# Up products in three passes of split fp32r operands, with the weights split during the warping, in a one-core decoder layer

## The chip, the cores and the metric

The kernel runs on one core of one Trainium2 chip. The metric is the device time of one execution in microseconds. Before the change it is 320.55 us, the median of 3 runs (320.29 to 320.7). A core has a matrix engine (TensorE, PE in the profile, its weight loads PEld), a vector engine (VectorE, DVE), a scalar engine (ScalarE, ACT), a general engine (GpSimd, POOL), and SyncE (SP), which here only issues DMAs. Each engine runs its own instructions in order and waits for the others through semaphores.

## The reference, cut to what matters

There are 64 sequences of 64 tokens, 128 wide, all in fp32.

```python
x = x + gated_scan(layernorm(x))                  # stage 1
x = x + align(ctx, layernorm(x))                  # stage 2: dynamic time warping, 64 pairs of 64 x 64
x = x + ffn(layernorm(x))                         # stage 3: shared expert + 1 of 7 experts per token

def _swiglu(h, w1, w2, w3):
    return jax.nn.silu(h @ w1.T) * (h @ w3.T) @ w2.T
# ffn: I = 352 hidden columns, E = 7 experts
shared_out = _swiglu(x, sw1, sw2, sw3)
probs = sigmoid(clip(x @ router_w.T + routing_bias, -50, 50));  p, sel = top_k(probs, 1)
for e in range(E):
    y = _swiglu(xf, ew1[e], ew2[e], ew3[e])
    switched = switched + where(sel == e, p, 0)[:, None] * y
return 0.5 / total_weight * shared_out + switched / total_weight      # total_weight = 0.5 + p
```

The two products with `w1` and `w3` are the up products; the one with `w2` is the down product.

## The kernel before, in words

The 4096 tokens are 32 tiles of 128 rows, or 8 chunks of 4 tiles (`CT`, width `CW` = 512).

Stage 1 (`chunk`, L285) is a software pipeline over the 8 chunks and ends with the distances of all sequence pairs, which go through DRAM into `near`. The first 20 us of it also start the loads of all weights (`w13_sb`, the up weights of the seven experts and the shared one, 8 x 704 columns, and `w2_sb`).

Stage 2 is the warping. ScalarE takes square roots (L497, L498) in four blocks of rows. VectorE then walks 32 rows, forward and backward halves on different partitions (L539 to L548). After rows 16, 28 and 32 ScalarE makes the gates (`gates`, L510) for the block of rows that is complete, and three rows later VectorE needs them in `spread` (L524). Then VectorE walks back over 31 steps (L583), in which TensorE gets 16 products of ones (`keep_busy`, L578) that nobody reads. TensorE is otherwise idle here.

Stage 3, first part: turns 0 to 9 (the loop at L911) align, normalise and turn the chunks (`align` L677, `normed` L696, `turned` L703, `keep_turned` L709), compute the router's products (`logits` L717), route (`route`), and put rows into the experts' table in DRAM (`put_rows` L789, an indirect DMA by GpSimd for each tile). Between these stand the steps of the generator `shared()`, which compute the shared expert: `up(c, k)` makes two products of 512 tokens for a third of the hidden columns (L810, L812) in a ring of four PSUM banks, ScalarE takes silu (L814), VectorE multiplies (L822), `down_all` (L798) and `finish_x3` (L841) end the chunk. All of it is issued in program order; nothing is scheduled but by that order and the semaphores.

Stage 3, second part: 38 tiles of 128 rows that are sorted by expert (`sp_tiles`, `pe_tiles`, `act_tiles`, `dve_tiles`, `pool_tiles`). SP loads a tile's rows into one of `XB` = 8 buffers of `xs` (L994); the load waits until the output of the tile 8 before has landed (`s_o`, L992). TensorE turns the rows (L1003), VectorE copies them from PSUM (`xsT`, L1064), TensorE makes the two up products of 352 columns with the expert's weights (L1015, L1016), ScalarE silu (L1052), VectorE the product (L1073), TensorE turns it (L1041), ScalarE copies it (L1057, L1058), TensorE makes the down product (L1031), VectorE scales (L1082), and GpSimd adds the rows to the output with an indirect DMA (L1089). In one iteration `s` TensorE does the up products of tile s, turns the rows of tile s+2, makes the down product of tile s-2, and turns the hidden values of tile s-1, in that order.

Of the kernel before, what the change touches and what calls it, by code (L numbers as in the profile page):

```python
# [53 lines left out]
def program(nc, x, ctx, ctxT, w_gT, w_v, b_in, w_sT, b_s, w_oT, b_o, router, r_bias, w13, w2, out):  # L54
    pe, dve, act, pool, sp = nc.tensor, nc.vector, nc.scalar, nc.gpsimd, nc.sync
    stack = ExitStack()
    with stack:
# [3 lines left out]
        def sb(name, shape, dt=F32, at=stack):  # L61
            return at.enter_context(nc.sbuf_tensor(name, shape, dt))
# [16 lines left out]
        w13_sb = sb("w13_sb", [P, NE + 1, 2 * HID])  # L79
# [58 lines left out]
        near = sb("near", [P, HT2, T])  # L138
        dd = sb("dd", [P, HT2, T])
# [36 lines left out]
        with ExitStack() as st:  # L176
# [28 lines left out]
            d2 = sb("d2", [P, 2, CT, T], at=st)  # L205
# [258 lines left out]
        loan = sb("loan", [P, NT, D])  # L464

        with ExitStack() as st:
# [15 lines left out]

            fetch_table(ACT.Sqrt)
# [20 lines left out]
            m_nl, m_up, m_gate, m_stop, m_dF = ({} for _ in range(5))  # L504

# [29 lines left out]
            for i in range(HT2 + 2):  # L535
# [94 lines left out]
        mk = sb("mk", [P, 2, CT, P])  # L630
        xT = sb("xT", [P, TOK])
        pay = sb("pay", [P, NT, ROW])
# [6 lines left out]
        xsT = sb("xsT", [P, 2, P])  # L639
# [161 lines left out]
        def up(c, k):  # L801

            j, kw = c * KC + k, KW[k]
            xc = xT[:, c * CW:(c + 1) * CW]
# [7 lines left out]
            m_u = pe_done(pe.matmul(RING[u][0:kw, :], w13_sb[:, SH, wu], xc, start=True, stop=True))  # L812
# [36 lines left out]
        def shared():  # L849

            last, m_y = None, None
            for c in range(NC):
# [10 lines left out]
                multiply(c, 1, *last)  # L863
                if c:
# [46 lines left out]
        for turn in range(NC + 2):  # L911
# [44 lines left out]
        while next(expert, "end") != "end":  # L956
# [4 lines left out]
        s_x, s_xT, s_a, s_u, s_g, s_h, s_t, s_hT, s_y, s_ys = (sem("tile_" + n) for n in  # L961
            ("x", "xT", "a", "u", "silu", "h", "turned", "hT", "y", "y_out"))
# [4 lines left out]
        w13_flat = w13_sb[:, :, :].rearrange("p e h -> p (e h)")  # L967
# [28 lines left out]
        def pe_tiles():  # L996
# [11 lines left out]
            for s in range(NS + 2):  # L1008
                i, j, k = s % 2, (s + 1) % 2, s % 4
                if s < NS:  # L1010
# [4 lines left out]
                    pe.matmul(A[i][:, 0:HID], xsT[:, i, :], w13_flat[:, bass.ds(base, HID)], start=True, stop=True).then_inc(s_a, 1)  # L1015
                    pe.matmul(U[i][:, 0:HID], xsT[:, i, :], w13_flat[:, bass.ds(base + HID, HID)], start=True, stop=True).then_inc(s_u, 1)  # L1016
# [27 lines left out]
        def act_tiles():  # L1044

            for s in range(NS + 1):
                i, j = s % 2, (s + 1) % 2
                if s < NS:
# [3 lines left out]
                    act.activation(g[:, i, 0:HID], A[i][:, 0:HID], ACT.Silu).then_inc(s_g, 1)  # L1052
                if s >= 1:
# [6 lines left out]
        def dve_tiles():  # L1060

            def copy_x(s):
                dve.wait_ge(s_x, s + 1)
                dve.tensor_copy(xsT[:, s % 2, :], X[s % 2]).then_inc(s_xT, 1)  # L1064

            for s in range(2):
                copy_x(s)
            for s in range(NS + 2):
# [7 lines left out]
                if s + 2 < NS:  # L1076
                    copy_x(s + 2)
# [15 lines left out]
        after(pe, m_ek, *m_w13.values(), *m_w2.values(), *(free[("ring", i)] for i in range(NR)), free[("h", 0)], free[("h", 1)])  # L1093
# [43 lines left out]
```

## Time and profile before

| | before |
|---|---|
| median of 3 runs | 320.55 us (320.29 to 320.7) |
| profiled execution, its own time | 317.82 us |
| its span in the trace | 316.6 us |
| PE busy | 234.5 us (74%) |
| DVE busy | 199.0 us (63%) |
| POOL busy | 154.8 us (49%) |
| ACT busy | 135.5 us (43%) |
| mean granted clock of TensorE | 0.927 |

The profile is of one execution. Busy shares are averages over stages with different limits: stage 1 ends at about 82 us, stage 2 at about 130 us, the first part of stage 3 at about 222 us. Matmuls are pipelined, so what one costs is the distance from its start to the next one's start and not its duration.

### The profile page before, as it was taken

How to read it: one execution, taken by the hardware profiler on the slowest of the kernel's cores; microseconds unless marked ns; L12 is line 12 of the kernel's file. 1: busy time of each engine (PE TensorE's matmuls, PEld its weight loads, DVE VectorE, ACT ScalarE, POOL GpSimd, SP SyncE). 2: the span in 40 equal slices, each digit the busy share in tenths (PEclk: the TensorE clock that was granted, in tenths of full speed). 3: DMA queues.
4: the chain of work that ended last, by engine and by line, in shares of the span. 5: the costliest groups of instructions: out<-in, count | busy, mean ns of one | idle time of the engine just before them, and what ended most of it. 6: DMA issues, size and time to landing. Idle time of an engine off the chain costs nothing.

```text
span 316.6 us, 5408 instructions
## 1 busy us (share of the span) xinstructions
PE 234.5 (74%) x1337; PEld 169.9 (54%) x1337; DVE 199.0 (63%) x819; ACT 135.5 (43%) x374; POOL 154.8 (49%) x229
## 2 busy tenths in 40 slices
PE   1086598987200004869999999998899999999993
PEld 1033366776200001437757666667578787878782
DVE  0479999883079998877787756673544454444441
ACT  1467558655261120478654422220344434343441
POOL 7166777566300000033147777270067676767676
PEclk9999979999955555999999999999999999999998
DMA  7999402121400000000012122072333434434440
GB/s 205 315 333 394 156 3 51 33 66 39 110 5 0 0 2 1 0 1 1 2 42 67 46 84 87 21 174 76 77 35 55 57 56 53 67 48 64 52 42 3
DMA packets 35661, 23.12 MB, mean 73 GB/s; under 512 B 8384, under 2 KB 32960, under 8 KB 35520
## 3 DMA queue, kind: packets, MB, share of 16 engines
q1 hardware_dynamic: 27720, 18.15, 20.7%
q0 software_dynamic: 6496, 4.24, 9.5%
q10 hardware_dynamic: 1416, 0.40, 0.6%
q8 instruction: 12, 0.20, 0.3%
q14 instruction: 17, 0.14, 0.1%
HBM read 14.53 MB, written 8.50 MB: 73 GB/s over the span
## 4 chain that ended last, share of the span: by engine, by line
PE 26%; POOL 19%; issue 9%; DVE 2%; DMA 1%; ACT 1%; SPq 0%; POOLq 0%; ACTq 0%; DVEq 0%
POOL out L1089 18%; PE bank L810 6%; PE bank L812 6%; PE bank L798 6%; PE bank L677 2%; PE bank L717 2%; DMA xs<-routed 1%; PE bank L703 1%; PE bank L1015 1%; PE bank L1016 1%; DVE bn L161 1%; DVE xr L684 0%; PE bank L578 0%; ACT pay L696 0%; DVE xr L841 0%
## 5 line engine op out<-in xcount | busy, mean ns | idle before, releaser
L1089 POOL DMA_INDIRECT out<-loan,xs x38 | 58.8, 1547 | 42.4 <-DVE loan L1082 39.2
L170 POOL TENSOR_TENSOR rstds<-ve,half 128x4 f32<-128x4 f32 x24 | 27.7, 1155 | 42.5 <-DVE ve L168 37.7
L1073 DVE TENSOR_TENSOR loan<-bank,loan 128x352 f32<-128x352 f32 x38 | 19.9, 524 | 36.5 <-PE bank L1016 36.5
L789 POOL DMA_INDIRECT routed<-pay,pos_i x32 | 31.6, 987 | 16.3 <-ACT loan L814 5.9
L1057 ACT COPY h_ffn<-bank 128x256 f32<-128x256 f32 x38 | 14.1, 372 | 46.3 <-PE bank L1041 46.3
L1031 PE MATMUL bank<-w_sb,h_ffn 128*128 (+1 forms) x228 | 31.9, 276 | 1.4 <-ACT h_ffn L1058 1.4
L1031 PEld LDWEIGHTS bank<-w_sb,h_ffn 128*128 128x128 f32 (+1 forms) x228 | 28.6, 191 | 7.6 <-issue 7.2
L814 ACT ACTIVATE loan<-bank 128x512 f32<-128x512 f32 (+1 forms) x24 | 14.2, 594 | 38.3 <-PE bank L810 33.4
L1015 PE MATMUL bank<-w_sb,xsT 128*128 x76 | 28.9, 462 | 0.0
L1016 PE MATMUL bank<-w_sb,xsT 128*128 x76 | 28.7, 459 | 0.0
L798 PEld LDWEIGHTS bank<-w_sb,h_ffn 128*128 128x128 f32 (+1 forms) x192 | 22.6, 191 | 5.0 <-DVE h_ffn L822 1.9
L810 PE MATMUL bank<-xT,w_sb 128*128 128x512 f32 (+1 forms) x48 | 25.3, 608 | 0.0
L812 PE MATMUL bank<-xT,w_sb 128*128 128x512 f32 (+1 forms) x48 | 24.6, 593 | 0.0
L558 PE MATMUL bank<-R,swap 128*128 128x65 f32 x2 | 0.7, 434 | 31.5 <-DVE yu L548 31.5
L798 PE MATMUL bank<-w_sb,h_ffn 128*128 128x128 f32 (+1 forms) x192 | 22.8, 275 | 0.8 <-DVE h_ffn L822 0.8
L644 POOL IOTA pay<- 128x32 int32 x1 | 0.3, 263 | 46.6 <-PE bank L578 46.6
L1052 ACT ACTIVATE loan<-bank 128x352 f32<-128x352 f32 x38 | 17.6, 463 | 9.7 <-PE bank L1015 7.5
L161 DVE BATCH_NORM_STATS2 bn<-xr 128x6 f32<-128x128 f32 x96 | 20.9, 280 | 0.5
L1016 PEld LDWEIGHTS bank<-w_sb,xsT 128*128 128x128 f32 x76 | 14.5, 190 | 8.0
L1041 PE MATMUL bank<-ident,loan 128*128 128x128 f32 (+1 forms) x114 | 18.8, 273 | 0.0
L578 PE MATMUL bank<-warm 128*128 128x512 bf16 x36 | 10.5, 443 | 9.8 <-DVE junk L583 9.8
L822 DVE TENSOR_TENSOR h_ffn<-bank,loan 128x512 f32<-128x512 f32 (+1 forms) x24 | 16.4, 687 | 2.0 <-PE bank L774 0.7
(209 smaller groups left out, 546.9 us busy)
## 6 DMA issues: line engine op xcount, KB each, us to landing
w_sb<-in_w SPq DMA_DIRECT2D x8, 352.0 KB, 7.6
xs<-routed SPq DMA_DIRECT2D x38, 65.0 KB, 2.2
xr<-in_x SPq DMA_DIRECT2D x8, 256.0 KB, 5.8
cn<-in_ctx SPq DMA_DIRECT2D x8, 256.0 KB, 6.2
cT<-in_ctxT SPq DMA_DIRECT2D x8, 256.0 KB, 6.0
out<-xr SPq DMA_DIRECT2D x8, 256.0 KB, 2.5
w_sb<-in_w SPq DMA_DIRECT2D x8, 192.0 KB, 9.3
dist<-d SPq DMA_DIRECT2D x7, 128.0 KB, 2.0
```

Of the source, the lines that this page charges most:

```text
L161: marks = [dve_done(dve.bn_stats(bn[:, g, t, :], xr[:, c * CT + t, :])) for t in range(CT)]
L170: return pool_done(pool.tensor_tensor(rstds[:, k, s], ve[:, k, s], half[:, s], ALU.pow))
L789: pool.indirect_dma_start(routed, bass.IndirectOffsetOnAxis(ap=pos_i[:, n:n + 1], axis=0), pay[:, n, :], None, bounds_check=TABLE - 1).the ...
L798: ins = pe.matmul(o, hk, w, start=(k == 0), stop=(k == KC - 1), skip_group_check=True)
L810: m_a = pe_done(pe.matmul(RING[a][0:kw, :], w13_sb[:, SH, wa], xc, start=True, stop=True))
L812: m_u = pe_done(pe.matmul(RING[u][0:kw, :], w13_sb[:, SH, wu], xc, start=True, stop=True))
L1015: pe.matmul(A[i][:, 0:HID], xsT[:, i, :], w13_flat[:, bass.ds(base, HID)], start=True, stop=True).then_inc(s_a, 1)
L1016: pe.matmul(U[i][:, 0:HID], xsT[:, i, :], w13_flat[:, bass.ds(base + HID, HID)], start=True, stop=True).then_inc(s_u, 1)
L1031: m = pe.matmul(Y[i][:, 0:D], h[0:KW[q], i, q, 0:P], w2_flat[0:KW[q], bass.ds(base + q * D, D)], start=(q == 0), stop=(q == KC - 1), skip_ ...
L1041: m = pe.transpose(HT[j][0:KW[q], q * P:(q + 1) * P], g[:, j, q * P:q * P + KW[q]], ident[:, :])
L1073: dve.tensor_tensor(g[:, i, 0:HID], U[i][:, 0:HID], g[:, i, 0:HID], ALU.mult).then_inc(s_h, 1)
L1089: pool.indirect_dma_start(out_rows, bass.IndirectOffsetOnAxis(ap=xs[:, s % XB, ROW - 1:ROW].bitcast(U32), axis=0), y[:, s % 4, :], None, b ...
```

## The change

The up products are computed from operands that are split in two: a high part, which is the fp32 value cast to fp32r, and a low part, the exact rest. `three()` makes each product as high x high, high x low and low x high, three fp32r matmuls into one bank instead of one fp32 matmul. The router, the down products and the transposes stay as they are.

The weights are split during stage 2, in 11 pieces of 512 columns: ScalarE casts the raw piece to `w13_hi`, TensorE makes identity x raw (fp32) minus identity x high (fp32r) in a PSUM bank, and ScalarE casts that to `w13_lo`. Seven pieces stand in the forward walk at rows 4 to 17, four in the first steps of the walk back. The rows of a chunk are split by `split_rows` (ScalarE casts, VectorE subtracts), the rows of a tile by `high_x` on ScalarE and `low_x` on VectorE, in the place of VectorE's one copy. Some buffers move to the right side of SBUF, and `xT_hi`, `xT_lo` take the room of the raw weights.

```diff
+            def high_part(k):
+                e = (k * CW) // (2 * HID), ((k + 1) * CW - 1) // (2 * HID)
+                a = slice(k * CW, (k + 1) * CW)
+                after(act, *(m_w13[i] for i in e))
+                weights["hi", k] = act_done(act.copy(hi_flat[:, a], raw_flat[:, a]))
+                o = LOW[k % len(LOW)]
+                after(pe, *(m_w13[i] for i in e), weights.get(("lo", k - len(LOW))))
+                pe_done(pe.matmul(o[:, :], ident[:, :], raw_flat[:, a], start=True, stop=False))
+                pe.wait_ge(*weights["hi", k])
+                weights["rest", k] = pe_done(pe.matmul(o[:, :], minus_r[:, :], hi_flat[:, a], start=False, stop=True))
+            def low_part(k):
+                act.wait_ge(*weights["rest", k])
+                weights["lo", k] = act_done(act.copy(lo_flat[:, k * CW:(k + 1) * CW], LOW[k % len(LOW)][:, :]))
+            def split_weights(k, odd_step, end):
+                if odd_step and 0 <= k - 1 < splits and ("lo", k - 1) not in weights:
+                    low_part(k - 1)
+                elif not odd_step and k < end:
+                    high_part(k)
...
+                if 4 <= i < 18:
+                    split_weights((i - 4) // 2, i % 2, 7)
                 if i in gates_at:
                     gates(gates_at[i])
...
+                step = HT2 - 1 - i
+                split_weights(7 + step // 2, step % 2, splits)
...
+        def split_rows(c):
+            a = slice(c * CW, (c + 1) * CW)
+            act.wait_ge(*old("xT", c))
+            m = act_done(act.copy(xT_hi[:, a], xT[:, a]))
+            dve.wait_ge(*m)
+            mark("split", c, dve_done(dve.tensor_tensor(xT_lo[:, a], xT[:, a], xT_hi[:, a].bitcast(F32), ALU.subtract)))
+        def three(o, left, right):
+            (a_hi, a_lo), (b_hi, b_lo) = left, right
+            pe.matmul(o, a_hi, b_hi, start=True, stop=False, skip_group_check=True)
+            pe.matmul(o, a_hi, b_lo, start=False, stop=False, skip_group_check=True)
+            return pe.matmul(o, a_lo, b_hi, start=False, stop=True, skip_group_check=True)
...
-            pe.wait_ge(*old("xT", c))
-            after(pe, m_w13[SH], free.get(("ring", a)))
-            m_a = pe_done(pe.matmul(RING[a][0:kw, :], w13_sb[:, SH, wa], xc, start=True, stop=True))
+            pe.wait_ge(*old("split", c))
+            after(pe, free.get(("ring", a)))
+            m_a = pe_done(three(RING[a][0:kw, :], (w13_hi[:, SH, wa], w13_lo[:, SH, wa]), xc))
...
                 last, m_up = m_up, up(c, 2)
                 multiply(c, 1, *last)
+                if c + 1 < NC:
+                    split_rows(c + 1)
                 if c:
                     finish_x3(c - 1, m_y)
...
+                if turn == 1:
+                    split_rows(0)
...
-                    pe.matmul(A[i][:, 0:HID], xsT[:, i, :], w13_flat[:, bass.ds(base, HID)], start=True, stop=True).then_inc(s_a, 1)
-                    pe.matmul(U[i][:, 0:HID], xsT[:, i, :], w13_flat[:, bass.ds(base + HID, HID)], start=True, stop=True).then_inc(s_u, 1)
+                    left = xs_hi[:, i, :], xs_lo[:, i, :]
+                    three(A[i][:, 0:HID], left, (hi_flat[:, bass.ds(base, HID)], lo_flat[:, bass.ds(base, HID)])).then_inc(s_a, 1)
+                    three(U[i][:, 0:HID], left, (hi_flat[:, bass.ds(base + HID, HID)], lo_flat[:, bass.ds(base + HID, HID)])).then_inc(s_u, 1)
...
+            def high_x(s):
+                act.wait_ge(s_x, s + 1)
+                act.copy(xs_hi[:, s % 2, :], X[s % 2]).then_inc(s_xh, 1)
...
+                if s + 2 < NS:
+                    act.wait_ge(s_u, s + 1)
+                    if s >= 2:
+                        act.wait_ge(s_y, s - 1)
+                    high_x(s + 2)
...
-            def copy_x(s):
-                dve.wait_ge(s_x, s + 1)
-                dve.tensor_copy(xsT[:, s % 2, :], X[s % 2]).then_inc(s_xT, 1)
+            def low_x(s):
+                dve.wait_ge(s_xh, s + 1)
+                dve.tensor_tensor(xs_lo[:, s % 2, :], X[s % 2], xs_hi[:, s % 2, :].bitcast(F32), ALU.subtract).then_inc(s_xT, 1)
```

The order of the instructions moves in three places. The first is ScalarE in stage 2, between the last square root and the first gates. Before, the gates follow at once (L498 is the square root, L510 the gates, `nl` what VectorE's forward walk leaves for them):

```order
L497 ACTIVATE dd<-near 64x1152
L498 ACTIVATE dd<-near 64x1152
L510 ACTIVATE gate<-nl 128x16x64
L510 ACTIVATE gate<-nl 128x12x64
L510 ACTIVATE gate<-nl 128x4x64
```

Now seven high parts (`w_hi`, L520) and five low parts (`w_lo`, L530) stand between them; the gates are L546:

```order
L503 ACTIVATE dd<-near 64x1152
L520 CAST w_hi<-w_sb 128x512 x2
L530 CAST w_lo<-bank 128x512
L520 CAST w_hi<-w_sb 128x512
L530 CAST w_lo<-bank 128x512
L520 CAST w_hi<-w_sb 128x512
L530 CAST w_lo<-bank 128x512
L520 CAST w_hi<-w_sb 128x512
L530 CAST w_lo<-bank 128x512
L520 CAST w_hi<-w_sb 128x512
L530 CAST w_lo<-bank 128x512
L520 CAST w_hi<-w_sb 128x512
```

```order
L546 ACTIVATE gate<-nl 128x16x64
L530 CAST w_lo<-bank 128x512
L546 ACTIVATE gate<-nl 128x12x64
L546 ACTIVATE gate<-nl 128x4x64
L520 CAST w_hi<-w_sb 128x512
```

So the gates of the first block moved behind twelve casts, and the rest of the splitting behind the last gates.

The second place is ScalarE at the end of a chunk of the shared expert. `loan` is the silu's output, 96x512 the chunk's last third. Before:

```order
L814 ACTIVATE loan<-bank 128x512 x2
L814 ACTIVATE loan<-bank 96x512
L814 ACTIVATE loan<-bank 128x512 x2
L814 ACTIVATE loan<-bank 96x512
L1052 ACTIVATE loan<-bank 128x352 x2
```

Now the cast of the next chunk's rows stands behind the silu of the last third:

```order
L873 ACTIVATE loan<-bank 128x512 x2
L873 ACTIVATE loan<-bank 96x512
L759 CAST xT_hi<-xT 128x512
L873 ACTIVATE loan<-bank 128x512 x2
L873 ACTIVATE loan<-bank 96x512
```

On VectorE the subtraction stands behind the product of the second third (L881) and ahead of the sum of the chunk before (L900):

```order
L881 TENSOR_TENSOR h_ffn<-bank,loan 128x512
L761 TENSOR_TENSOR xT_lo<-xT,xT_hi 128x512
L900 SCALAR_TENSOR_TENSOR xr<-bank,w_sh,xr 128x128 x4
L881 TENSOR_TENSOR h_ffn<-bank,loan 96x512
```

So a cast by ScalarE and a subtraction by VectorE now stand between the last silu of a chunk and the next chunk's first product.

The third place is an iteration over the experts' tiles. ScalarE before (silu, then the two copies of the turned hidden values):

```order
L1052 ACTIVATE loan<-bank 128x352
L1057 COPY h_ffn<-bank 128x2x128
L1058 COPY h_ffn<-bank 96x128
L1052 ACTIVATE loan<-bank 128x352
L1057 COPY h_ffn<-bank 128x2x128
```

ScalarE now has the cast of the rows of tile s+2 between them:

```order
L1121 ACTIVATE loan<-bank 128x352
L1111 CAST xs_hi<-bank 128x128
L1131 COPY h_ffn<-bank 128x2x128
L1132 COPY h_ffn<-bank 96x128
L1121 ACTIVATE loan<-bank 128x352
L1111 CAST xs_hi<-bank 128x128
```

So VectorE's `xs_lo`, which stands where its copy stood, ahead of the scaling of tile s-2, now follows an instruction of ScalarE that follows the down product.

## Rows read from the trace of the kernel before

**Rows 1.** Windows: its us; PE, PEld, DVE, ACT, POOL busy (instructions); PEclk; DMA share; GB/s

```profile
85.90:122.80 36.90, 0.66 (x2) 0.50 (x2) 32.53 (x175) 9.72 (x15) 0.00 (x0) 0.50 0.03 8
122.90:126.70 3.80, 3.80 (x9) 1.29 (x10) 3.41 (x24) 0.00 (x0) 0.00 (x0) 0.50 0.00 0
126.80:314.00 187.20, 177.09 (x1019) 128.72 (x1017) 106.96 (x392) 78.63 (x214) 100.74 (x95) 1.00 0.28 51
...
157.70:190.00 32.30, 30.88 (x175) 21.28 (x174) 22.21 (x98) 13.64 (x31) 21.40 (x27) 1.00 0.19 58
```

**Rows 2.** Timeline of one tile: start, us, engine, line, tiles, count, [idle <-releaser]

```profile
263.19 0.76 PE L1015 MATMUL bank<-w_sb,xsT 128*128 x2
...
264.37 0.27 PE L1003 MATMUL bank<-ident,xs 128*128 128x128 f32 x1
264.48 0.83 PE L1031 MATMUL bank<-w_sb,h_ffn 128*128 x6
...
265.48 0.76 PE L1015 MATMUL bank<-w_sb,xsT 128*128 x2
...
265.56 0.34 DVE L1082 TENSOR_SCALAR loan<-bank,xs 128x128 f32<-128x128 f32 x1
```

**Rows 3.** Timelines: tile 21's output and the next load into its buffer

```profile
277.03 0.34 DVE L1082 TENSOR_SCALAR loan<-bank,xs 128x128 f32<-128x128 f32 x1
...
278.15 1.54 POOL L1089 DMA_INDIRECT out<-loan,xs  x1 [0.75 <-DVE loan L1082]
...
282.01 0.33 SPq L994 DMA_DIRECT2D xs<-routed  x1
...
285.02 0.27 PE L1003 MATMUL bank<-ident,xs 128*128 128x128 f32 x1
```

**Rows 4.** L1089 and L994 by line: microseconds from issue to landing

```profile
DMA to landing us min/median/max: 2.7/3.4/4.2
...
DMA to landing us min/median/max: 1.8/2.2/3.8
```

**Rows 5.** GpSimd's timeline, last indirect DMA

```profile
313.79 1.55 POOL L1089 DMA_INDIRECT out<-loan,xs  x1 [0.42 <-issue]
```

**Rows 6.** TensorE's timeline in stage 1, fp32r passes (L327, L374, L375) among fp32

```profile
47.04 0.27 PE L363 MATMUL bank<-ident,halves 128*128 128x128 f32 x1
47.07 0.48 PE L327 MATMUL bank<-bo,one_r 128*128 128x512 f32 x1
47.39 0.41 PE L330 MATMUL bank<-w_o,h 128*128 128x128 f32 x2
...
63.13 0.44 PE L373 MATMUL bank<-sT,cT 128*128 128x128 f32 x2
63.32 0.31 PE L374 MATMUL bank<-normT,pick_r 128*128 128x128 f32 x1
...
63.57 0.44 PE L373 MATMUL bank<-sT,cT 128*128 128x128 f32 x2
```

**Rows 7.** Shared expert: timelines of TensorE and ScalarE, one piece of a chunk

```profile
216.02 1.02 PE L810 MATMUL bank<-xT,w_sb 128*96 128x512 f32 x2
216.88 1.02 PE L812 MATMUL bank<-xT,w_sb 128*96 128x512 f32 x2
...
217.08 0.59 ACT L814 ACTIVATE loan<-bank 96x512 f32<-96x512 f32 x1 [3.80 <-PE bank L810]
```

**Rows 8.** ScalarE's fp32r cast of 128x1024 (L257), and VectorE's 128x512 sum, by line

```profile
L257 ACT CAST pick_r<-pick x1: 1039/1039/1039, 11.2 to 11.2; 128x1024 fp32r<-128x1024 f32 x1
...
L684 DVE TENSOR_TENSOR xr<-bank,xr 128x512 f32<-128x512 f32 x8 | 5.5, 690 | 7.3 <-PE bank L677 7.2
```

**Rows 9.** Stage 2, timelines of ScalarE and VectorE around the first gates

```profile
92.63 1.16 ACT L498 ACTIVATE dd<-near 64x1152 f32<-64x1152 f32 x1
99.01 1.06 ACT L510 ACTIVATE gate<-nl 128x1024 bf16<-128x1024 bf16 x1 [5.22 <-DVE nl L543]
...
101.59 2.32 DVE L524 TENSOR_TENSOR_SCAN F<-gate,stop 128x1040 bf16<-128x1040 bf16 x1
```

More of the change, by code:

```diff
@@ L78, in program @@
         xr = sb("xr", [P, NT, D])
-        w13_sb = sb("w13_sb", [P, NE + 1, 2 * HID])
+        early = ExitStack()
+        w13_sb = sb("w13_sb", [P, NE + 1, 2 * HID], at=early, side="right")
+        minus_r = sb("minus_r", [P, P], F32R)
         w2_sb = sb("w2_sb", [P, NE + 1, KC, D])
@@ L137, in program @@
         RR = 4
-        near = sb("near", [P, HT2, T])
-        dd = sb("dd", [P, HT2, T])
+        near = sb("near", [P, HT2, T], at=early, side="right")
+        dd = sb("dd", [P, HT2, T], at=early, side="right")
         R = sb("R", [P, RR, T + 1])
@@ L464, in program @@
         loan = sb("loan", [P, NT, D])
+        w13_hi = sb("w13_hi", [P, NE + 1, 2 * HID], F32R)
+        w13_lo = sb("w13_lo", [P, NE + 1, 2 * HID], F32R)
         with ExitStack() as st:
@@ L504, in program @@
             m_nl, m_up, m_gate, m_stop, m_dF = ({} for _ in range(5))
+            hi_flat, lo_flat = (w[:, :, :].rearrange("p e h -> p (e h)") for w in (w13_hi, w13_lo))
+            raw_flat = w13_sb[:, :, :].rearrange("p e h -> p (e h)")
+            LOW = [bank[k] for k in (2, 3, 4, 6, 7)]
+            weights = {}
+            def high_part(k):
[11 more added lines that the diff above has]
+                weights["lo", k] = act_done(act.copy(lo_flat[:, k * CW:(k + 1) * CW], LOW[k % len(LOW)][:, :]))
+            splits = (NE + 1) * 2 * HID // CW
+            def split_weights(k, odd_step, end):
[3 more added lines that the diff above has]
+                    high_part(k)
             def gates(k):
@@ L630, in program @@
         mk = sb("mk", [P, 2, CT, P])
+        early.close()
         xT = sb("xT", [P, TOK])
+        xT_hi = sb("xT_hi", [P, TOK], F32R, side="right")
+        xT_lo = sb("xT_lo", [P, TOK], F32R, side="right")
         pay = sb("pay", [P, NT, ROW])
@@ L638, in program @@
         h = sb("h_ffn", [P, 2, KC, CW])
-        xsT = sb("xsT", [P, 2, P])
+        xs_hi = sb("xs_hi", [P, 2, P], F32R)
+        xs_lo = sb("xs_lo", [P, 2, P], F32R)
         s_put, s_x3 = sem("s_put"), sem("x3_out")
@@ L803, in up @@
             j, kw = c * KC + k, KW[k]
-            xc = xT[:, c * CW:(c + 1) * CW]
+            xc = [x[:, c * CW:(c + 1) * CW] for x in (xT_hi, xT_lo)]
             a, u = (2 * j) % NR, (2 * j + 1) % NR
@@ L807, in up @@
             wu = slice(HID + k * P, HID + k * P + kw)
-            pe.wait_ge(*old("xT", c))
-            after(pe, m_w13[SH], free.get(("ring", a)))
-            m_a = pe_done(pe.matmul(RING[a][0:kw, :], w13_sb[:, SH, wa], xc, start=True, stop=True))
+            pe.wait_ge(*old("split", c))
+            after(pe, free.get(("ring", a)))
+            m_a = pe_done(three(RING[a][0:kw, :], (w13_hi[:, SH, wa], w13_lo[:, SH, wa]), xc))
             after(pe, free.get(("ring", u)))
-            m_u = pe_done(pe.matmul(RING[u][0:kw, :], w13_sb[:, SH, wu], xc, start=True, stop=True))
+            m_u = pe_done(three(RING[u][0:kw, :], (w13_hi[:, SH, wu], w13_lo[:, SH, wu]), xc))
             after(act, m_a, free.get(("g", j % 2)))
@@ L960, in program @@
         A, U, Y, HT = (bank[3], bank[0]), (bank[4], bank[5]), (bank[7], bank[1]), (bank[6], bank[2])
-        s_x, s_xT, s_a, s_u, s_g, s_h, s_t, s_hT, s_y, s_ys = (sem("tile_" + n) for n in
-            ("x", "xT", "a", "u", "silu", "h", "turned", "hT", "y", "y_out"))
+        s_x, s_xh, s_xT, s_a, s_u, s_g, s_h, s_t, s_hT, s_y, s_ys = (sem("tile_" + n) for n in
+            ("x", "x_hi", "x_lo", "a", "u", "silu", "h", "turned", "hT", "y", "y_out"))
         s_xi = [sem(f"tile_in{k}") for k in range(XB)]
@@ L1044, in act_tiles @@
         def act_tiles():
+            def high_x(s):
+                act.wait_ge(s_x, s + 1)
+                act.copy(xs_hi[:, s % 2, :], X[s % 2]).then_inc(s_xh, 1)
+            for s in range(2):
+                high_x(s)
             for s in range(NS + 1):
@@ L1076, in dve_tiles @@
                 if s + 2 < NS:
-                    copy_x(s + 2)
+                    low_x(s + 2)
                 if s >= 2:
@@ L1091, in pool_tiles @@
                                           compute_op=ALU.add).then_inc(s_o[s % 4], 16)
-        after(pe, m_ek, *m_w13.values(), *m_w2.values(), *(free[("ring", i)] for i in range(NR)), free[("h", 0)], free[("h", 1)])
+        after(pe, m_ek, *m_w2.values(), *(free[("ring", i)] for i in range(NR)), free[("h", 0)], free[("h", 1)])
         after(act, free[("h", 0)], free[("h", 1)], free[("g", 0)], free[("g", 1)])
```

10 lines of the change are left out of this document (5 added, 5 removed).

## The prediction
> **What bounds the kernel now.** I read the busy table first and then the windows. TensorE is busy 74% of the span, but not evenly. In stage 2 the walks of VectorE are the path: VectorE works 32.53 of 36.90 us and TensorE 0.66, at the low clock [rows 1]. From 126.8 us to the end TensorE is busy 177 of 187 us at the full clock, so there its instruction stream is the path until a wait shows otherwise [rows 1].
>
> The timeline of one expert tile says how. TensorE starts tile after tile 2.29 us apart (263.19 to 265.48), with no idle time noted: 1.18 for the two up products, 0.11 for turning the rows, 1.00 for the down product (0.67) and the turning of the hidden values (0.33) [rows 2]. One up product is two fp32 passes of 352 columns and takes 0.59; a pass 0.295. GpSimd follows VectorE's L1082 by 0.78 (277.37 to 278.15) and works 1.54; its idle 0.75 is named as a wait for VectorE [rows 3]. The chain of waits is drawn through GpSimd, but that is TensorE's pace passed on: the last indirect DMA starts 0.42 after the one before it, so GpSimd alone can go at 1.97 [rows 5]. In the shared expert a product is 0.86 (216.02 to 216.88) [rows 7], and 48 of them stand in TensorE's stream.
>
> **What an fp32r pass costs.** L327 is one fp32r pass of 512 columns. The 128-column pass before it starts at 47.04 and takes 0.11, so L327 runs from about 47.15, and the next starts at 47.39: 0.24, against 0.43 for an fp32 pass of 512 columns [rows 6, 7]. Part of that is the change of type; alone one column a cycle at 2.4 GHz is 0.213. I take 0.216. Seen the worst way (from its own start) it is 0.32. The four passes of 128 columns L373 (two), L374, L375 take 0.44, 0.11 each, so with 128 columns fp32r gains nothing, and 0.11 is also a bound for a weight load; a pass of 352 columns at 0.147 covers it [rows 6].
> So three fp32r passes of 512 columns are 0.65 where two fp32 ones were 0.86, and three of 352 are 0.44 to 0.47 where two were 0.59.
> A weight load fits under the pass before it in these rows. The Trainium skill, "TensorE: Matmul & The Clock Gate", section "Part 3: Packing small matmuls — row/col tiling", says that LDWEIGHTS overlaps with a running matmul only if they use different row groups, which these do not. It speaks against a change that makes 2 loads a product into 3. The trace disagrees: 352 columns at two cycles each are 0.293, and the passes are 0.295 apart. By that rule a product would be 3 x (0.147 + 0.107) = 0.76; it is a rival below.
>
> **Stage 2, the splitting.** Eleven pieces: a cast by ScalarE, two fp32 passes and one fp32r pass by TensorE, a cast from PSUM. All but the part before the first gates is hidden: TensorE and ScalarE are idle for most of the 36.90 us [rows 1]. The first gates are wanted: L510 runs at 99.01 to 100.07, and L524 on VectorE starts at 101.59, so there is 1.5 us of slack [rows 9]. Now seven high and five low casts stand ahead of them, from 93.79 (end of L498). A high cast is 0.6 (half of 1.04, and some fixed part) [rows 8], a low one like L814's read of a bank, 0.55 [rows 7]. Alone: 7 x 0.6 + 5 x 0.55 = 7.0, gates end at 93.8 + 7.0 + 1.1 = 101.9, 0.3 late. But each low part waits for TensorE, which is at the low clock: a piece is 2 x 0.85 + 0.43 = 2.13 there and 1.08 at the full one. The clock rose at about 126.75, 3.9 us after L578 began at 122.89 (0.50 until then, 1.00 after) [rows 1]. If it rises as long after the casts begin, at about 98.4, then low parts 0 to 4 can be cast at 95.1, 97.2, 99.0, 100.1 and 101.2, the seventh high part ends at 102.3 and the gates at 103.4: 1.9 late, behind which all of VectorE's walk waits. If it never rises, the fifth rest is ready at 103.6 and the gates end at 105.9, 4.3 late. I take +1.9 (0 to 4.3). The four later pieces stand behind the last gates and are done about 5 us before ScalarE is next wanted. They also raise TensorE's clock sooner, which gains nothing, since the end of VectorE's walk is what is waited for.
>
> **Stage 3, shared expert.** 48 products x 0.21 = -10.1 us of TensorE. Against it stands a new wait: the first product of chunk c+1 needs `xT_lo`, which needs `xT_hi`, which ScalarE makes behind the silu of the last third. From the start of L810's successor: the product 0.65, silu begins 0.20 after it (217.08 is 1.06 after 216.02, of which 0.86 are the product) [rows 7], silu 0.5, cast 0.6, subtraction 0.69 (as L684 [rows 8]), handovers 0.1: 2.7. TensorE is done with both products after 1.3. The wait is 1.4. Between turns 2 and 9 something lies in between: aligning, 8 passes, or turning and logits, 12 passes, at 0.11 each [rows 6], so 0.4 or 0.2 are left at chunks 1 to 4, together 1.2. At chunks 5, 6 and 7 nothing does: 3 x 1.4 = 4.2. Chunk 0 waits for cast and subtraction after L709: 1.0. Sum +6.4. VectorE is busy 22.21 of 32.30 us in the routing turns [rows 1] and now also waits in order for ScalarE's cast, with the finishing of the chunk before and the next sum of the alignment behind it: +1.0 (0 to 4.4, the waits at chunks 1 to 4 in full and more). GpSimd's 32 row puts are not reached by this: they end some 4 us before the last shared sum. Stage 3, first part: -10.1 + 6.4 + 1.0 = -2.7 (-8 to +1).
>
> **Stage 3, expert tiles.** The entry is one ScalarE cast later: +0.35. Then TensorE's tile is 2.29 - 2 x (0.59 - 0.455) = 2.02, about 0.27 less. Inside the iteration the extra cast fits: ScalarE has about 1.7 us of work and VectorE 1.2. But the buffers of `xs` form a ring. A load waits for the landing of the output 8 tiles before. From L1082's end at 277.37: 0.78 to GpSimd, 3.86 until SP issues the load at 282.01, and the rows turned at 285.02, which on that tile was TensorE's own pace [rows 3]; with the median landings 3.4 and 2.2 and SP's handover it is 0.78 + 3.4 + 0.15 + 2.2 = 6.55 [rows 4]. Before that lie four iterations and the way from the turning in the fourth one to L1082's end: 265.90 - 264.37 = 1.53 [rows 2], now 0.34 more, since VectorE waits for ScalarE's cast: 1.87. Eight iterations must hold all of it: 8P = 4P + 1.87 + 6.55 + 0.05, so P = 2.12. Before, the same sum was 2.03, hidden below 2.29; now it is above TensorE's 2.02. Landings scatter (2.7 to 4.2, 1.8 to 3.8 [rows 4]), and TensorE's order passes late ones on; I take P = 2.15 to 2.16. So 33 tiles x 0.14 = 4.5, the first four iterations, whose loads need no wait, 4 x 0.27 = 1.1, and the last two 0.6: -6.2. GpSimd's 1.97 is below that.
>
> **Sum.** +1.9 - 2.7 + 0.35 - 6.2 = -6.65. The profiled execution took 317.82 (its span is 316.6 and 1.2 lie around it), so 311.2; the median of the runs is 2.7 above the profiled one, so 313.9 us for the median.
>
> **Rivals.**
> 1. The ring doesn't bind (loads come sooner than the medians say). Then the tiles run at 2.02: 37 x 0.27 + 0.6 = -10.6 instead of -6.2, 309.5. For it: before, the load was back in time on each tile; against it: the sum above.
> 2. All of TensorE's savings reach the end: -10.1 - 10.6 from 320.55, 299.9. Against it: the cast and subtraction at each chunk stand in the order of instructions.
> 3. Slower: the ring's round trip grows, because outputs and loads share the DMA queues and now come 6% oftener. If output to landed load takes 7.5 instead of 6.55, P = 2.35 and the tiles lose 33 x 0.055 = 1.8 instead of winning 6.2: 321.9. The other terms sum to -0.45, so it decides from P = 2.31 on, a round trip of 7.3. For it: one landing of 4.2 and one of 3.8 would do it; against it: DMA share 0.28.
> 4. No change: TensorE stays at the low clock through the splitting (+2.4 on my term) and VectorE's in-order wait costs the full 4.4 at chunks 1 to 4: 320.7.
> 5. Slower by much: weight loads are not covered with fp32r. 48 x 0.10 + 37 x 0.34 more than before, and the waits: about 347. The four 0.11 passes speak against it. That fp32r gives nothing by itself is in this case too.
>
> **Chances.** Forecast 0.53; rival 1 0.17; rival 2 0.05; rival 3 0.11; rival 4 0.11; rival 5 0.03. The forecast's own range is 311 to 317.5 (term by term: splitting 0 to 4.3, VectorE's waits, P 2.10 to 2.22). For 8 in 10 the range goes to rival 1 and to rival 4: 307.5 to 320.7. A measurement of this kernel can tell 0.2%, 0.6 us. Faster is the forecast, rivals 1 and 2 and a third of rival 4: 0.79; same 0.05 of rival 4 and the edge of rival 3; slower the rest, 0.16.
>
> **What would show it.** The starts of three passes of L766 to L768 with 352 columns 0.15 apart, with 512 columns 0.22. L524's successor waits for ScalarE's gates, about 2 us. TensorE idle ahead of the first product of chunks 5, 6 and 7, 1.4 us each, released by VectorE's `xT_lo`. In the tiles TensorE idle ahead of the turning of rows, released by the DMA into `xs`, 0.1 to 0.2 a tile on average from the ninth tile on, and VectorE's L1082 0.3 later after the down product than now. The prediction is wrong if the tile period is 2.02 or above 2.25, if the chunks show no wait, or if TensorE runs its passes no faster.

## The result: 1.6% slower, and the profile after

The changed kernel takes 325.58 us (median of 24 runs, 320.9 to 327.63); the kernel before took 318.7 us in the same session (24 runs, 316.01 to 320.7). The ratio is 1.0164, 95% interval 1.0128 to 1.02. Ten of the changed kernel's 24 runs lie above 325.7 us and count as slow; the ratio is taken from the other 14, whose median is 324.4 us, and the profiled execution below (325.79 us) is just over that line. The prediction was faster, 313.9 us, with 320.7 as its upper end: it was wrong in sign.

The profiled execution took 325.79 us, its span is 324.6. The page of the profile after, busy times and the granted clock in 40 slices:

```profile
PE 246.0 (76%) x1494; PEld 198.5 (61%) x1494; DVE 202.9 (63%) x827; ACT 160.0 (49%) x443; POOL 156.0 (48%) x229
PEclk9999979999759559979989899999999999999999
```

TensorE is busy 11.5 us longer than before, although each product is cheaper, and its clock now dips in the stretch from 130 us on, where it was steady. Three milestones split the 7.96 us by which the span grew. The end of stage 2 (VectorE's last write of `reach`) went from 130.07 to 132.06: +1.99. From there to the last shared row (`finish_x3` of chunk 7) it was 92.83 us and is 101.54: +8.71. From the first turning of rows in the tiles (which starts about 0.4 us ahead of the last shared row) to the end it was 94.2 and is 91.4: -2.8. The windows of the kernel after between these milestones (columns as in [rows 1]):

```profile
132.06:233.60 101.54, 85.54 (x521) 70.04 (x519) 67.16 (x270) 45.16 (x109) 44.19 (x56) 0.95 0.17 48
233.17:324.55 91.38, 83.61 (x608) 78.31 (x608) 41.43 (x116) 45.89 (x152) 58.81 (x38) 1.00 0.39 52
```

and the first of them in the kernel before:

```profile
130.07:222.90 92.83, 85.94 (x472) 58.02 (x470) 63.44 (x264) 40.79 (x100) 43.01 (x56) 1.00 0.18 51
```

So stage 2 is as predicted (+1.9), the tiles win half of what was predicted, and the shared expert turns a forecast of -2.7 into +8.7. There TensorE's busy time did not fall (85.94 to 85.54), and its idle time (the window less the busy time) rose from 6.9 to 16.0 us.

**The passes.** Timeline of TensorE, kernel after, a third of a chunk in the shared expert, then one of a tile (start, us, as in [rows 2]):

```profile
207.52 0.48 PE L766 MATMUL bank<-xT_hi,w_hi 128*96 128x512 f32 x1
207.83 0.39 PE L767 MATMUL bank<-xT_lo,w_hi 128*96 128x512 f32 x1
208.06 0.40 PE L768 MATMUL bank<-xT_hi,w_lo 128*96 128x512 f32 x1
...
210.37 0.50 PE L766 MATMUL bank<-xT_hi,w_hi 128*128 128x512 f32 x1 [1.14 <-DVE xT_lo L761]
...
249.79 0.41 PE L766 MATMUL bank<-w_hi,xs_hi 128*128 x1
250.03 0.32 PE L767 MATMUL bank<-w_lo,xs_hi 128*128 x1
250.19 0.32 PE L768 MATMUL bank<-w_hi,xs_lo 128*128 x1
```

The passes are 0.233 us apart with 512 columns and 0.16 with 352. (The first fp32r pass behind an fp32 one takes 0.31 to the next start, but itself starts 0.03 us behind the fp32 pass and not 0.11.) A product is 0.70 instead of 0.86, and 0.48 instead of 0.59. The weight loads are covered here too (TensorE runs 1494 loads for 1494 passes, and a pass with its own load still takes 0.16 us): the Trainium skill's rule ("TensorE: Matmul & The Clock Gate", section "Part 3: Packing small matmuls — row/col tiling", as in the prediction) isn't what happens.

**The waits.** What TensorE waited for between the end of stage 2 and the last shared row, after (total, times, longest):

```profile
PE bank L766 <- DVE xT_lo L761: 4.1, 5, 1.2
PE bank L747 <- ACT pay L740: 3.6, 2, 2.9
PE bank L776 <- DVE pos_i L838: 2.7, 2, 1.6
PE bank L766 <- DVE h_ffn L881: 1.9, 2, 1.3
PE bank L857 <- DVE h_ffn L881: 1.2, 1, 1.2
PE bank L721 <- DVE mk L714: 0.7, 1, 0.7
PE bank L935 <- DVE pos_i L838: 0.6, 1, 0.6
```

The first row is the wait I had forecast, and it is smaller than forecast: 1.2 us at chunks 5, 6 and 7, and 0.5 in all ahead of them. The others but two (L747's 2.9, L721's 0.7) are mostly new: `pos_i` is the routing, `h_ffn` the shared expert's own product. Both are VectorE's, and VectorE's waits tell why. After, then before:

```profile
DVE xT_lo L761 <- ACT xT_hi L759: 16.9, 7, 4.3
DVE loan L794 <- PE bank L776: 4.8, 3, 3.3
DVE xr L900 <- PE bank L857: 4.7, 2, 3.0
```

```profile
DVE xr L841 <- PE bank L798: 9.1, 5, 3.0
DVE xr L684 <- PE bank L677: 7.2, 6, 2.4
```

Before, VectorE waited for TensorE, which cost nothing. Now it stands 16.9 us with the subtraction at the head of its queue, waiting for a ScalarE cast that stands behind a silu that waits for TensorE. Behind it in VectorE's order are the finishing of the last chunk, the next product and the routing. The two timelines at chunk 6, ScalarE and VectorE, after:

```profile
208.50 0.59 ACT L873 ACTIVATE loan<-bank 96x512 f32<-96x512 f32 x1 [3.46 <-PE bank L768]
208.99 0.60 ACT L759 CAST xT_hi<-xT 128x512 fp32r<-128x512 f32 x1
...
209.63 0.69 DVE L761 TENSOR_TENSOR xT_lo<-xT,xT_hi 128x512 fp32r<-128x512 f32 x1 [2.75 <-ACT xT_hi L759]
210.24 1.12 DVE L900 SCALAR_TENSOR_TENSOR xr<-bank,w_sh,xr 128x128 f32<-128x128 f32 x4
211.27 0.68 DVE L881 TENSOR_TENSOR h_ffn<-bank,loan 96x512 f32<-96x512 f32 x1
...
212.39 0.17 DVE L838 CAST pos_i<-loan 128x8 int32<-128x8 f32 x1
```

The rows to be cast, chunk 7's, had been in `xT` since 191.90 (L753's copy at 191.31 takes 0.59). VectorE stood 2.75 us, and the last `pos_i`, for which L935 on TensorE waits at 212.62, came behind it all.

**The clock.** TensorE, after, at the second of its falls in this stage:

```profile
165.69 1.03 PE L776 MATMUL bank<-rt,xT 128*128 128x8 f32 x8 [1.05 <-DVE pos_i L838]
166.80 0.50 PE L766 MATMUL bank<-xT_hi,w_hi 128*128 128x512 f32 x1
...
167.92 0.63 PE L766 MATMUL bank<-xT_hi,w_hi 128*128 128x512 f32 x1
168.35 0.63 PE L767 MATMUL bank<-xT_lo,w_hi 128*128 128x512 f32 x1
```

From 167.2 to 170.6 the granted clock is 0.50 (1.2 GHz), and the passes are 0.43 apart instead of 0.233. The same happens from 139.9 to 143.3, while TensorE waits 2.9 us for L747, and from 184.3 to 187.7, behind the 1.6 us wait for `pos_i`. In the profile before there is no fall between 126.8 us and the end. The kernel before has the same wait of 2.9 us ahead of its turning of chunk 0 (L703), and no fall behind it. The runs of the changed kernel differ by this in part: the three at 320.9 to 321.2 us had a mean clock of 0.95 and the one at 327.5 us 0.924, but one at 323.3 us had 0.952 and one at 327.6 us 0.934.

**The tiles.** TensorE's own tile is 2.07 us, but the 28 turnings from tile 8 to tile 36 are 2.25 apart in the mean: ten of the distances are 2.06 to 2.08, the others 2.18 to 2.75. In ten of the 28 the turning starts 0.14 us behind the landing of its rows, the shortest that occurs; before, the landing was at least 0.57 ahead, and all 28 distances were 2.29 or 2.30. L1065 (the turning) by its line, after (here and in experiment 1 cut to what matters):

```profile
L1065 PE MATMUL bank<-ident,xs x38: 270/272/302, 233.2 to 311.6; 128*128 128x128 f32 x38
its engine sat idle before it (us, times) until:
  DMA xs<-routed: 1.4, 4
  DVE xr L900: 0.7, 1
```

The idle rows show only 1.4 us. The rest hides in longer distances: a turning that comes late also has the down product behind it late. In the ten it starts 0.21 us or more behind the turning instead of 0.11, and takes 0.1 longer (246.48 to 248.76 is 2.28 with no idle noted).

### The profile page after: what moved, and what is told of

It reads as the page before. It is cut to its first block, busy times and chain, and to the rows that moved or that the text cites. A ratio compares the mean times of both kernels' runs of the same rounds, so it can differ in the third digit from the quotient of the medians.

```text
span 324.6 us, 5927 instructions
## 1 busy us (share of the span) xinstructions
PE 246.0 (76%) x1494; PEld 198.5 (61%) x1494; DVE 202.9 (63%) x827; ACT 160.0 (49%) x443; POOL 156.0 (48%) x229
## 4 chain that ended last, share of the span: by engine, by line
PE 44%; DVE 22%; issue 9%; DMA 9%; ACT 8%; POOL 5%; ACTq 2%; DVEq 0%; SPq 0%; POOLq 0%
PE bank L857 7%; PE bank L1094 4%; PE bank L766 4%; POOL out L1163 4%; PE bank L768 4%; PE bank L767 4%; DMA out<-loan,xs 3%; DVE junk L621 3%; PE bank L311 2%; DVE bn L163 2%; DMA xs<-routed 2%; PE bank L313 2%; PE bank L332 2%; PE bank L375 2%; DMA bo<-in_b_o 2%
## 5 line engine op out<-in xcount | busy, mean ns | idle before, releaser
L1094 PE MATMUL bank<-w_sb,h_ffn 128*128 (+1 forms) x228 | 33.1, 281 | 1.4 <-ACT h_ffn L1132 1.4
L1111 ACT CAST xs_hi<-bank 128x128 fp32r<-128x128 f32 x38 | 10.0, 266 | 39.8 <-PE bank L1094 34.1
L766 PE MATMUL bank<-w_hi,xs_hi 128*128 x76 | 27.7, 364 | 0.7 <-DVE xs_lo L1138 0.7
L1138 DVE TENSOR_TENSOR xs_lo<-bank,xs_hi 128x128 fp32r<-128x128 f32 x38 | 11.0, 290 | 25.6 <-ACT xs_hi L1111 25.6
L766 PE MATMUL bank<-xT_hi,w_hi 128*128 128x512 f32 (+1 forms) x48 | 21.6, 449 | 6.1 <-DVE xT_lo L761 4.1
L768 PE MATMUL bank<-w_hi,xs_lo 128*128 x76 | 24.6, 323 | 0.0
L767 PE MATMUL bank<-w_lo,xs_hi 128*128 x76 | 24.5, 323 | 0.0
L525 PE MATMUL bank<-w_hi,minus_r 128*128 128x512 f32 x11 | 11.1, 1010 | 12.8 <-ACT w_hi L520 12.8
L768 PE MATMUL bank<-xT_hi,w_lo 128*128 128x512 f32 (+1 forms) x48 | 19.7, 410 | 0.0
L767 PE MATMUL bank<-xT_lo,w_hi 128*128 128x512 f32 (+1 forms) x48 | 19.6, 407 | 0.0
```

Source lines behind the costliest of these rows:

```text
L766: pe.matmul(o, a_hi, b_hi, start=True, stop=False, skip_group_check=True)
L767: pe.matmul(o, a_hi, b_lo, start=False, stop=False, skip_group_check=True)
L768: return pe.matmul(o, a_lo, b_hi, start=False, stop=True, skip_group_check=True)
L1094: m = pe.matmul(Y[i][:, 0:D], h[0:KW[q], i, q, 0:P], w2_flat[0:KW[q], bass.ds(base + q * D, D)], start=(q == 0), stop=(q == KC - 1), skip_ ...
```

## The experiments

All start from the changed kernel except the last. Times are medians, ratios are against the kernel before, run beside them (318.1 to 319.65 us). Where a time is set against the changed kernel's, that is its 325.58 us from another session, so such a difference is known to a us or so.

**1. Twelve buffers in the ring of the tiles** (e1_ring12).

```diff
-        XB = 8
+        XB = 12
```

> The changed kernel with 12 buffers of xs instead of 8, nothing else. Theory (the round trip of the xs buffers bounds the expert tiles): the pitch of the row turnings falls from 2.25 us to TensorE's own 2.07, no landing comes within 0.2 us of its use any more, and the time falls by 28 x 0.18 = 5 us. Rival (ScalarE's and VectorE's hand-overs of the split rows set the pitch): the pitch stays at 2.2 to 2.25 and the time within 1 us.

Measured: 319.58 us, ratio 0.9966 (0.9921 to 1.001), 6 us under the changed kernel. From the first turning to the end it is 86.2 us instead of 91.4, and TensorE no longer waits for rows at all:

```profile
L1065 PE MATMUL bank<-ident,xs x38: 270/271/300, 232.1 to 305.4; 128*128 128x128 f32 x38
its engine sat idle before it (us, times) until:
  DVE xr L900: 0.7, 1
```

The turnings are 2.078 apart, 2.07 or 2.08 all but once. The ring cost 5.2 us, and 2.07 is TensorE's own pace.

**2. The rows split earlier** (e2_rows_early). Nothing is left out; ScalarE's cast and VectorE's subtraction change places in the program.

```diff
...
-                if c + 1 < NC:
-                    split_rows(c + 1)
...
         for turn in range(NC + 2):
+            if 2 <= turn <= NC + 1:
+                low_rows(turn - 2)
...
                 keep_turned(turn - 1)
-                if turn == 1:
-                    split_rows(0)
+                high_rows(turn - 1)
```

`high_rows` is the cast alone, `low_rows` the subtraction alone; the first cut is in `shared()`.

> The changed kernel with the rows of a chunk split as soon as they are turned: the cast right behind the copy of the turned rows, the subtraction at the start of the next turn, so neither stands in the shared expert's generator any more. Theory (the place of the split costs: TensorE waits at chunks 5 to 7 and VectorE is held in order behind ScalarE's cast, 16.9 us of waiting in all): the waits of TensorE for xT_lo (4.1 us) go, most of the 6.7 us of its waits for pos_i, before_t and h_ffn too, and the time falls by 6 to 9 us. Rival (only the three waits of 1.2 us are the price): it falls by 3.6 us, and the waits for pos_i stay. Second rival (TensorE's clock is what was lost): no more than 1 us.

Measured: 316.58 us, ratio 0.9906 (0.9872 to 0.994), 0.9% faster than the kernel before and 9 us under the changed kernel. The part between end of stage 2 and last shared row is 91.8 us instead of 101.5. TensorE's idle time in it is 9.3 us instead of 16.0; its waits for `xT_lo` are gone, and VectorE's for the cast are 4.8 us in 3 times. What TensorE still waits for most:

```profile
PE bank L747 <- ACT pay L740: 3.4, 2, 2.9
PE bank L780 <- DVE pos_i L842: 2.1, 2, 1.1
PE bank L770 <- DVE h_ffn L885: 1.0, 2, 0.6
```

The place of the split, not the split, makes the change slower. Two falls of the clock are left in this profile.

**3. Four of the seven early pieces of the weights behind the first gates** (e3_gates_first).

```diff
-                if 4 <= i < 18:
-                    split_weights((i - 4) // 2, i % 2, 7)
+                if 4 <= i < 10:
+                    split_weights((i - 4) // 2, i % 2, 3)
+                if 18 <= i < 26:
+                    split_weights(3 + (i - 18) // 2, i % 2, 7)
```

> The changed kernel with three of the weight pieces ahead of the first gates instead of seven, four between the first and the second gates. Theory (the first gates behind twelve casts hold VectorE's walk for 2 us): the first spread starts at about 101.6 us again and the time falls by 2 us. Rival (the table of the splitting costs elsewhere, or the second gates are now late): the second spread is late by as much and the time stays within 0.5 us.

Measured: 322.97 us, ratio 1.0109 (1.0052 to 1.0165), 2.6 us under the changed kernel. ScalarE, here and in the changed kernel:

```profile
98.59 1.06 ACT L546 ACTIVATE gate<-nl 128x1024 bf16<-128x1024 bf16 x1 [0.98 <-DVE nl L579]
```

```profile
102.41 1.06 ACT L546 ACTIVATE gate<-nl 128x1024 bf16<-128x1024 bf16 x1
...
103.57 2.32 DVE L560 TENSOR_TENSOR_SCAN F<-gate,stop 128x1040 bf16<-128x1040 bf16 x1 [2.15 <-ACT gate L546]
```

With only three pieces ahead the gates wait for VectorE again, L560 starts at 101.17 with no wait, and stage 2 ends 2.4 us earlier (129.65). In the changed kernel the gates stood behind casts and VectorE's L560 idled 2.15 us for them.

**4. One pass less in the tiles** (e5_two_passes). The tiles' products leave out low rows x high weights.

> The changed kernel without the third pass, low rows x high weights, in the expert tiles (so that part of the product is left out). TensorE's own tile is 2 x 0.16 us shorter, 1.75. Theory (the ring of 8 buffers bounds the tiles): the pitch stays at 2.15 to 2.25 us. Rival (TensorE bounds): it falls to about 1.97, where GpSimd's pitch seen before ends it, and the time by 8 us or more.

Measured: 323.2 us in one run, with a profile. The shortest distance between turnings is 1.95, the mean 2.23, and TensorE waits 7.9 us in 10 times for rows: with a tile 0.12 shorter the mean distance falls by only 0.02 to 0.03.

The tile got 0.12 shorter and not 0.32 because ScalarE came near the bound. Its copies of the hidden values stand behind the new cast, and the down product waits for them:

```profile
267.44 0.27 ACT L1117 CAST xs_hi<-bank 128x128 fp32r<-128x128 f32 x1 [1.05 <-PE bank L1100]
...
267.99 0.27 ACT L1138 COPY h_ffn<-bank 96x128 f32<-96x128 f32 x1
...
268.39 0.93 PE L1100 MATMUL bank<-w_sb,h_ffn 128*128 x6
```

In 20 of the first 34 tiles the down product starts 0.13 or 0.14 us behind the last copy; in experiment 1, with three passes, all but one leave 0.34 or 0.35.

The profile showed something else as well. Its shared expert is that of the changed kernel, with as much idle time (17.0 us, the same waits of 2.9 and 1.7 us among it), but this execution had no fall of the clock there:

```profile
130.88:229.10 98.22, 81.25 (x521) 66.43 (x519) 67.16 (x271) 45.04 (x109) 44.50 (x56) 1.00 0.18 50
```

98.2 us against 101.5, and TensorE busy 81.25 against 85.54. That led to the next experiment. It also says that a wait of such length doesn't bring a fall each time. Its one fall ahead of the end comes in the tiles, at 308.4 us, behind a wait of 2.0 us for rows.

**5. TensorE kept busy in three of its waits** (e7_clock).

```diff
         def turned(c):
+            if c == 0:
+                keep_busy(12)
...
         def logits(c):
+            if c in (3, 5):
+                after(pe, old("x2", c + 2))
+                for _ in range(4):
+                    pe_done(pe.matmul(ALIGN[:, :], warm[:, 0:P], warm[:, :], start=True, stop=True))
```

> The changed kernel with bf16 passes of constants on TensorE (0.216 us each at the full clock) in three of its waits: 12 before the turning of chunk 0 (idle 2.95 us at 140.44 in the changed kernel's profile), 4 before the router's products of chunks 3 and 5 (idle 1.05 and 1.61 us at 165.69 and 182.65). The granted clock fell to 0.5 for 3.4 us right behind each of the three. Theory (the falls are paid): they go, each gives back at most 3.4/2 = 1.7 us of TensorE's work; the part from the bounds to the last shared row falls from 101.5 to 97 to 98.5 us (98.2 in a run without falls), the time from 325.6 to 321 to 323. Rival (TensorE waits for VectorE there anyway, so its clock costs nothing): 325 to 326.5, with or without falls.

Measured: 321.52 us, ratio 1.006 (1.0015 to 1.0104), 4 us under the changed kernel. The clock is 1.00 from 122.9 to 320.8 us. TensorE where it fell before:

```profile
164.43 0.81 PE L777 MATMUL bank<-warm 128*128 128x512 bf16 x3
165.43 1.03 PE L782 MATMUL bank<-rt,xT 128*128 128x8 f32 x8 [0.19 <-DVE pos_i L844]
166.53 0.50 PE L768 MATMUL bank<-xT_hi,w_hi 128*128 128x512 f32 x1
...
167.35 0.39 PE L768 MATMUL bank<-xT_hi,w_hi 128*128 128x512 f32 x1
167.58 0.39 PE L769 MATMUL bank<-xT_lo,w_hi 128*128 128x512 f32 x1
```

The passes are 0.23 apart again. The part is 98.3 us, 3.3 less: three falls cost about 1.1 us each net, less than the 1.7 that half a clock over 3.4 us can take.

**6. The shared expert alone back in fp32** (e4_shared_fp32). Its up products are single fp32 products on the unsplit rows and the high part of the weights; the weights' rest and the rows' split are left out there.

> The changed kernel with the shared expert's up products as single fp32 products again, on the unsplit rows and the high part of the weights alone (the rest of the weights is left out of these products, and the rows of the tokens are not split there); the expert tiles stay as changed. Theory (the splitting of rows in VectorE's order costs more than the passes give): the part from the bounds to the last shared row goes from 101.5 back to 92 to 94 us (92.8 before the change), the time from 325.6 to 317 (316 to 318.5). Rival (the part is long for another reason, the passes' weight loads or the clock): the part stays over 98 and the time over 322; if the passes' own gain of 7.6 us were real and the rest were not tied to the rows' split, the time would even rise, to 333.

Measured: 319.1 us, ratio 0.9995 (0.9953 to 1.0037). The part is 92.74 us, the 92.83 of before:

```profile
131.36:224.10 92.74, 85.80 (x472) 58.06 (x471) 63.26 (x262) 40.78 (x100) 43.12 (x56) 1.00 0.18 53
```

So in these profiles the shared expert's share of the change is +8.8 us, the falls of its clock included. The time came 2 us above the expectation. In the profiled execution (320.14 us) the tiles, which were not touched, took 95.2 us: the turnings are 2.39 apart, TensorE idle 5.3 us for rows. With eight buffers the landings decide from execution to execution; that they were as late in the other runs isn't shown.

**7. The tiles alone back in fp32** (e6_tiles_fp32). Their up products are single fp32 products on the high part of the weights (the rest left out), with VectorE's copy of the rows.

> The changed kernel with the expert tiles' up products as single fp32 products again, on the high part of the weights alone (their rest is left out there), and VectorE's copy of the rows as before; the shared expert stays as changed. Theory (the ring of eight buffers sets the tiles' pitch, so the three passes give only 0.04 us a tile): the pitch goes from 2.25 to 2.29 us, first row turning to end from 91.4 to 94 us, the time from 325.6 to 328 (327 to 329.5). Rival (TensorE's own time is the pitch and the passes bring all they save): 38 tiles lose 0.21 us each, 333.5.

Measured: 327.26 us, ratio 1.0223 (1.0189 to 1.0258). The turnings are 2.29 apart but for two, the first to the end is 94.1 us (94.2 before the change): the passes give the tiles 2.8 us of the 8 that TensorE saves.

**8. The three edits of 1 to 3 together** (e8_three_fixes).

> The changed kernel with the three edits together: the rows' cast behind the copy of the turned rows and their subtraction a turn later, three pieces of the weights ahead of the first gates and four behind, and twelve instead of eight buffers of rows in the expert tiles. Theory (three separate costs in three stretches): the gains add: rows -9.8 in the part between bounds and last shared row, gates -2.4 at the bounds, ring -5.2 behind the first row turning; from 325.6 to 308 (307 to 310), and 3 to 4% under the kernel before. Rival (what one gives back another wait takes, the late puts or the last stores above all): 312 or more.

Measured: 307.38 us, ratio 0.9604 (0.9567 to 0.9642). The expected sum was 308, so the three gains add.

**9. The same with the passes of experiment 5** (e9_fixes_clock).

> The kernel with the three edits together (307.4 us) and the bf16 passes in the waits ahead of the turning of chunk 0 (12) and of the router's products of chunks 3 and 5 (4 each). Theory (each fall of the granted clock behind a wait is paid with about 1.3 us; with the early subtraction two falls were left in this part): 304 to 306. Rival (with the rows' split out of the way the waits are short, the passes reach past them and cost as much as the falls): 307 to 309.

Measured: 307.04 us, ratio 0.9625 (0.9586 to 0.9664). The two intervals overlap: no difference from 8 is shown, and the time lies where the rival put it. The two windows of its profile, the part and the tiles:

```profile
130.26:220.20 89.94, 83.61 (x541) 68.13 (x539) 67.55 (x271) 45.55 (x109) 43.79 (x56) 1.00 0.18 54
219.80:306.00 86.20, 80.02 (x608) 78.14 (x608) 41.41 (x116) 46.01 (x152) 58.81 (x38) 1.00 0.40 55
```

The clock is full in both, where experiment 2's profile had 6.8 us at the low clock. The passes themselves take 20 x 0.216 = 4.3 us of TensorE, and part of that may lie outside the shortened waits; this isn't shown.

**10. The kernel before with twelve buffers** (e10_before_ring12), the same one-line edit. (The parenthesis on the prediction in the rival below is mistaken: the prediction too had the ring hidden before the change.)

> The kernel before the change with twelve instead of eight buffers of rows in its expert tiles, nothing else. In its profile every one of the 28 turnings from tile 8 on starts 2.29 us behind the one before. Theory (TensorE's own work is the pitch there, and the ring of eight binds only once the tile is shorter): the pitch stays 2.29 us and the time within 0.3% of the kernel before (318 to 320). Rival (the ring already binds before the change, as the prediction held): the pitch falls under 2.25 and the time by 1.5 us or more.

Measured: 317.46 us, ratio 0.9976 (0.994 to 1.0012): no change. The turnings stay 2.295 apart. The ring became a bound only through the change.

## Why the prediction was wrong, by its steps

**Passes.** Predicted 0.216 and 0.147, measured 0.233 and 0.16, so 48 shared products save 48 x 0.16 = 7.7 us and not 10.1. The row was there: L327 gave 0.24, of which I put a part down to the change of type, and I took the column count at 2.4 GHz instead [rows 6]. The 0.24 was nearly the price of every pass.

**Splitting in stage 2.** Predicted +1.9, measured +1.99, by the predicted mechanism (gates at 102.41 against a predicted 102.3; by these figures the term is 103.4 - 101.59 = 1.8), and experiment 3 took it away.

**Shared expert.** Predicted -2.7, measured +8.7; this is the step that failed. The prediction priced only TensorE's wait for `xT_lo` in full, gave VectorE's in-order wait +1.0, and put the clock in this stage at nothing. Three things in it:
- The waits that I listed came out smaller: 4.1 us for `xT_lo` against 6.4. What I priced at +1.0 (0 to 4.4), VectorE held in its order by the subtraction, is the larger: about 5 us of TensorE's idle time. I had asked what stands behind the wait, named the finishing and the alignment, and left out the next `h_ffn` and `pos_i`, for which TensorE waits itself. TensorE's idle time rose by 9.1 us in all, not 7.4. Experiment 2 shows that this place is the cause.
- A wait costs more than its idle time. The last pass before it shows 0.39 us where the next would have started at 0.233, and the first one behind it takes 0.31 to 0.34 to the next start: some 0.25 us. Idle stretches of 0.15 us or more went from 6 to 16, which makes 2.5 us, and by about that TensorE's busy time is too long in the execution without falls (81.25 against 85.94 - 7.7 = 78.2). This sum is worked out, not tested by itself.
- The falls of the clock. The prediction had none in stage 3. TensorE's busy time is 4.3 us longer with them (85.54 against 81.25 in experiment 4), and without them the part was 3.3 us shorter in experiments 4 and 5.

Together: -7.7 + 9.1 + 2.5 + 4.3 = +8.2 of the measured 8.7.

**Entry and tiles.** Predicted +0.35 - 6.2 = -5.85, measured -2.8. That the ring takes over as soon as TensorE's tile is shorter was right (experiments 1 and 10), and TensorE's own tile (2.02 predicted, 2.07 measured) nearly so. The pace was not: 2.25, where medians gave 2.12 and I took 2.155; 33 x 0.095 = 3.1 us. The way from a turning to VectorE's scaling four tiles on was 2.04 in the mean (1.94, and 2.14 behind a late turning) instead of 1.87, worth 0.04 in P. The rest is put down to the scatter of the landings: a late landing delays its tile and an early one gives nothing back, and each late turning adds about 0.2 us to TensorE's tile (2.27 instead of 2.07). I had added 0.03 to 0.04 for this; it is about 0.09, and 0.23 in experiment 6's profile. That the landings set the pace is shown by experiment 1; how the 0.09 comes about is argued.

**Rivals.** Rival 3 (P = 2.35) had half of its size in the tiles, rival 4 had the in-order wait near its full size, but it had its clock term in stage 2 and not in 3. I gave them as alternatives, and both came, beside a cost that neither named. A range whose upper end is one of them alone was too narrow. Rivals 1, 2 and 5 fell.

Two of the rivals' sums were wrong. Rival 3 left out the 1.1 + 0.6 us that the forecast counts for the first four and the last two tiles; with them it gives 320.2 us and not 321.9. Rival 4 added the full 4.4 to a forecast that already held 1.0 of it: 313.9 + 2.4 + 3.4 = 319.7 us and not 320.7, and that figure was the upper end of the range. Rival 3's reason was wrong too: outputs and loads don't share a queue. In the profile before the outputs' packets go through queue q0 and the loads' through q1; what they share is the 16 DMA engines.

## What to carry to other kernels

An instruction that waits at the head of an in-order engine should be priced by everything behind it that the bounding engine waits for, not by the wait for its own result; moving a cast to where its input is ready, and the subtraction that consumes it to a turn later, turned 1.6% slower into 0.9% faster. When a change shortens the bounding engine's period, ask which loop of buffers was just hidden below it, and size that loop by its late landings and not by its medians. The change with the three costs taken out runs at 307.4 us, 4% under the kernel before.

## What the runs showed of the hardware that I had not expected

- fp32r with 512 and 352 moving columns goes at 0.233 and 0.16 us a pass at the full clock, 9% above one column a cycle at 2.4 GHz; with 128 columns fp32 and fp32r passes are both 0.11 apart [rows 6].
- The granted clock can fall to 0.5 for 3.4 us in the midst of a stage in which TensorE is busy 84% of the time, during or just behind waits of 1.05 to 2.9 us, and not in every execution: between the end of stage 2 and the last shared row there are 3 falls in the changed kernel's profile and none in experiment 4's, with the same instructions there. The three profiles with an fp32 shared expert (before, experiments 6 and 10) have none either, though the wait of 2.9 us stands in the one before as well. Why one execution has them and another has not stays open.
